# Moving the output projection's offset out of the attention's steps, into the second norm and the second product

## The chip, the cores and the metric

The kernel runs on one core of one Trainium2 chip, as one launch. The metric is the device time of that launch in microseconds (us). Five engines work side by side, each with its own queue of instructions: TensorE (PE; its weight loads are listed apart as PEld), VectorE (DVE), ScalarE (ACT), GpSimd (POOL) and SyncE (SP), which here issues every DMA. They wait for each other on semaphores.

## The reference

One transformer layer for 64 batches of 128 rows and 512 columns, 16 heads of 32, all in fp32. What matters here:

```python
x = _ln(src) * (1.0 + scale) + shift          # scale, shift from a time step
# q, k, v; scores + attention_bias; mask; softmax; ctx
x = x + (ctx @ Wo + bo)                       # bo: 512 values, the same for each row
h = _ln(x) * g2 + beta2
ff = _gelu2(h @ W1 + b1) @ W2 + b2
return x + ff
```

So `bo` enters twice: in the rows that the second norm turns into `h`, and in the residual `x` to which `ff` is added at the end.

## The kernel before, in words

The program has a short setup block and two long blocks. `attention_block` goes through the 64 batches one by one; a *step* `t` handles one batch in a software pipeline: the scores and the softmax of batch `t`, the transposes, the context and the output projection of batch `t-1`, the residual of batch `t-2`, the projections of later batches, and the first norm of still later ones. Two steps make a pair (`b` is 0 or 1); the norm's statistics stand in the steps with b = 0, called even steps here. Four pairs are one turn of a loop; the first and last pairs are written out. The order of the work on each engine is written by hand in that engine's `step` function, and semaphores are counted, so that each engine may run ahead or lag.

The order that matters here, on DVE in a steady step: the sum of scores and bias for two groups of heads (`scores`, L778), the residual add (`add_residual`: L804 adds the first norm's output to the output projection in PSUM, L806 adds `bo`, broadcast over the partitions in `bo_bc`), the negated mask (L794), one more score add, the first maximum (L783), `invert` of the previous batch's last group of heads (L789), and then the rest: maxima, the normalization of the first norm (L119), statistics, the split of the context (L68, L70). POOL multiplies the exponentials by the reciprocal (`normalize_p`, L657) for the last group, and PE transposes the result (L915, four at a time) once DVE has also added the next batch's scores. POOL's own step begins with the residual of the first norm (L126, L128). PE's output projection (L889 to L891 into `psD`) is the last piece of its step and releases L804.

A row block is stored to a DRAM buffer `resid` by SP when `bo_added` says that L806 is done. The second norm (`SecondNorm`) reads `resid` in groups of four batches (`load`, L205) into `r` (`r0` for the first group): `statistics` (L209), `spread` (the variance, L53 to L63), `root` on POOL, `normalize` (L224), transposes and splits. Group 0 is done at the end of the attention (`on.end` counts the last steps: -7 is step 57).

`feed_block` runs the up product for 16 groups, each with 8 units `j` (`up`), then the down product (`down`). In the first up group the weights are still split (`Weights`: sums on POOL L162, `high` on ACT L323, `low` on DVE L328). In each up unit PE does seven products; DVE drains them with five adds (L1356, L1359, L1363, L1368, L1373), ACT copies two of them (p1 at L1268, p5 at L1273) and applies the gate, and POOL makes further sums (L1183, L1184, L1191, L1193). L1363 frees the p1 copy for the next unit, and PE's product 5, the fourth of a unit, waits for that next copy. `early` and `late` on DVE hold the second norm's work for the groups ahead: for group n+2 the statistics stand in units 5 and 6, the rows are loaded in unit 3. In the down product the residual rows are read again from `resid` (`load_rd`), `b2` is broadcast into `b2_bc`, POOL replaces its second half by a difference (L1250), and the sums are drained with that offset.

Of the kernel before, what the change touches and what calls it, by code (L numbers as in the profile page):

```python
# [27 lines left out]
P = 128  # L28
# [9 lines left out]
DMA = 16  # L38
# [139 lines left out]
class SecondNorm:  # L178


    def __init__(self, nc, ctx, resid, ident, psX, NB, FF, r0, r, hTf, T):
        sb = lambda name, shape, dt=F32: ctx.enter_context(nc.sbuf_tensor(name, shape, dt))
        sem = lambda name: ctx.enter_context(nc.semaphore(name))
        DM = resid.shape[2]
        self.DM, self.CH, self.NB, self.ident, self.psX = DM, DM // P, NB, ident, psX
        self.rows = resid.rearrange("b s n -> s b n")
        self.r0, self.r, self.hTf, self.T = r0, r, hTf, T
        self.st, self.part, self.mean, self.ve = sb("st2", [P, NB, 6]), sb("part2", [P, 4, NB]), sb("mean2", [P, NB]), sb("ve2", [P, NB])
        self.rstd, self.expo, self.g2_c, self.be_c = sb("rstd2", [P, NB]), sb("expo2", [P, NB]), sb("g2_c", [P, self.CH]), sb("be_c", [P, self.CH])
        self.b1_c = sb("b1_c", [P, FF // P])  # L190
        self.r_in = sem("r_in")
        self.stored, self.rows_ready, self.turned_early = [sem(f"r_out{b}") for b in range(2)], sem("r_ready"), None
        self.cols_in, self.expo_ok, self.bn_done, self.part_done, self.var_ready, self.rstd_ready, self.hn_ready = (
            sem("cols_in"), sem("expo_ok2"), sem("bn_done2"), sem("part_done2"), sem("var_ready2"), sem("rstd_ready2"), sem("hn_ready"))
        self.xt_done, self.xt_copied, self.t_part, self.t_sums, self.t_hi, self.t_ready = (
            sem("xt_done2"), sem("xt_copied2"), sem("t_part"), sem("t_sums"), sem("t_hi"), sem("t_ready"))
# [9 lines left out]

    def statistics(self, dve, n, b):
        at_least(dve, self.r_in, (n + 1) * DMA)
        dve.bn_stats(self.st[:, b, :], self.of(n)[:, b, :]).then_inc(self.bn_done, 1)  # L209
# [323 lines left out]
def attention_block(nc, d, w, norm, ada_rows, resid, psD, bq_s, bk_c, bv_bc, bo_bc, raw_o, wo_in, second, weights):  # L533
# [7 lines left out]
    with ExitStack() as ctx:  # L541
# [27 lines left out]
        ctx_hi, ctx_split, o_done, bo_added = sem("ctx_hi"), sem("ctx_split"), sem("o_done"), sem("bo_added")  # L569
# [22 lines left out]
        def _(sp):  # L592
# [7 lines left out]
            def store(t, b):  # L600
                at_least(sp, bo_added, t + 1)
# [164 lines left out]
        def _(dve):  # L766
# [34 lines left out]
            def add_residual(t, q, slot, b):  # L801
# [3 lines left out]
                at_least(dve, r_ready, t + 1)  # L805
                dve.tensor_tensor(rout[:, b, :], rout[:, b, :], bo_bc[:, :], ALU.add).then_inc(bo_added, 1)  # L806

            def step(p, u, b, on):
# [55 lines left out]
                if on.end == -7:  # L864
                    for m in range(second.NB):
# [138 lines left out]
def feed_block(nc, d, norm, weights, places, resid, gated, psX, out):  # L1004
# [6 lines left out]
    with ExitStack() as ctx:  # L1011
# [16 lines left out]
        b2_in, bb_ready = sem("b2_in"), sem("bb_ready")  # L1028
# [65 lines left out]
        def _(sp):  # L1094
# [52 lines left out]
            def down(n, j, u, first):  # L1147
# [7 lines left out]
                if first and j == 1:  # L1155
                    sp.wait_ge(s_ready, 4)
                    sp.dma_start(b2_bc[:, :], d["b2"].rearrange("(a f) -> a f", a=1).to_broadcast([P, DM])).then_inc(b2_in, DMA)
# [13 lines left out]

            run(sp, up, down, before_down)
# [6 lines left out]
        def _(pool):  # L1179
# [60 lines left out]
            def down(n, j, u, first):  # L1240
# [7 lines left out]
                if first and j == 3:  # L1248
                    pool.wait_ge(b2_in, DMA)
# [101 lines left out]
        def _(dve):  # L1351
# [44 lines left out]
            def late(n, j, u, first):  # L1396
                if first:
                    if j == 0:
                        for b in range(NB):
# [7 lines left out]
                if has(n, 2):  # L1407
                    if first and j in (6, 7):
                        norm.statistics(dve, n + 2, 2 * (j - 6))
                        norm.statistics(dve, n + 2, 2 * (j - 6) + 1)  # L1410
# [137 lines left out]
def layer(nc, d, out):  # L1548
# [7 lines left out]
    with ExitStack() as whole:  # L1556
# [33 lines left out]
        halves = gu[:, :, :, :].rearrange("p (s t) q n -> p s (t q) n", s=2)  # L1590
        places = (gu, s1p, (p1c, p5c), rd, [gs0, gs1], [gbuf0, halves[:, 1, :, :], halves[:, 0, :, :], gbuf1], gbuf_x,
                  [t[:, :, :] for t in (c1, e2, e4, u2d, u3d, e5)], b2_bc)
        with ExitStack() as ctx:
# [8 lines left out]
            second.turned_early = [xin, adab]  # L1602
            raws = [(raw_a[:, :, :], first.xn[:, :, :].rearrange("p b (s n) -> p (b s) n", n=2 * P))]
# [31 lines left out]
```

## Time and profile before

| what | value |
|---|---|
| time, median of 3 runs | 2489.56 us (2488.66 to 2496.43) |
| the profiled execution's own time | 2495.35 us |
| its span, first to last instruction | 2493.6 us |
| mean granted TensorE clock, share of full speed | 0.985 |
| PE busy | 2366.6 us (95%) |
| PE weight loads (PEld) busy | 2223.3 us (89%) |
| DVE busy | 1788.9 us (72%) |
| ACT busy | 1330.7 us (53%) |
| POOL busy | 1815.8 us (73%) |

Matmuls are pipelined and their ends are modelled, so a busy PE is not PE at its peak; the weight loads show its short stalls better. The shares are averages over the attention (up to about 1122 us), the up product (to about 1840) and the down product. Idle time of an engine is listed in front of the instruction that ended it, with the instruction that released it.

### The profile page before, as it was taken

Reading aid. Unit: us, or ns where it says so; the run is one execution under the profiler, and the core shown is the slowest. Engines: PE = TensorE matmul, PEld = TensorE weight load, DVE = VectorE, ACT = ScalarE, POOL = GpSimd, SP = SyncE. Lnnn points to the kernel's source line nnn. Section 1 sums busy time; section 2 is a strip of 40 time slices with the busy share of each in tenths; the row PEclk is TensorE's granted clock in tenths of the full one; section 3 lists DMA queues with packets and bytes.
Section 4 is the critical chain, followed back from the end, with each engine's and each line's share of the span. In section 5 each row is a group of like instructions: output and inputs, shape, how many; then the busy total and the mean of one; then the engine's idle time right before and its main releaser. Section 6 shows DMA issues by size and latency. Waiting matters only on the chain.

```text
span 2493.6 us, 61283 instructions
## 1 busy us (share of the span) xinstructions
PE 2366.6 (95%) x21010; PEld 2223.3 (89%) x21010; DVE 1788.9 (72%) x2919; ACT 1330.7 (53%) x3663; POOL 1815.8 (73%) x1787
## 2 busy tenths in 40 slices
PE   4999999999999999976999999999989999999998
PEld 3888888888888888866999999999989999999998
DVE  4788777777878778766767676767567777777776
ACT  2666666666666666664555555555543343433332
POOL 3777777777777777776777777777897767666775
PEclk8999999999999999998999999999999999999999
DMA  7434444344443444323343434343365665556563
GB/s 239 129 124 125 133 138 133 118 128 134 137 135 120 130 136 143 104 76 104 136 156 143 160 143 151 145 156 144 143 224 173 191 188 184 180 185 189 173 191 127
DMA packets 288978, 372.26 MB, mean 149 GB/s; under 512 B 28544, under 2 KB 202752, under 8 KB 288768
## 3 DMA queue, kind: packets, MB, share of 16 engines
q1 hardware_dynamic: 288768, 369.57, 45.5%
q8 instruction: 118, 1.93, 0.3%
q14 instruction: 92, 0.75, 0.1%
HBM read 251.81 MB, written 117.70 MB: 148 GB/s over the span
## 4 chain that ended last, share of the span: by engine, by line
PE 49%; POOL 3%; DVE 1%; issue 1%; ACT 0%; DMA 0%; SPq 0%; DVEq 0%; POOLq 0%; ACTq 0%
PE up L1490 14%; PE up L1488 14%; PE up L1489 14%; PE turn L1488 2%; PE turn L1489 2%; PE turn L1490 2%; PE turn L244 1%; POOL raw L162 1%; POOL gu L1184 0%; POOL s1p L1191 0%; POOL gu L1183 0%; DVE wc L328 0%; POOL gu L1193 0%; DMA gu<-gated 0%; DVE st L209 0%
## 5 line engine op out<-in xcount | busy, mean ns | idle before, releaser
L1488 PE MATMUL up<-T,wc 128*128 128x256 f32 x1792 | 512.3, 286 | 31.8 <-DVE gu L1368 10.0
L1490 PE MATMUL up<-T,wc 128*128 128x256 f32 x1792 | 509.6, 284 | 0.0
L1489 PE MATMUL up<-T,wc 128*128 128x256 f32 x1792 | 506.8, 283 | 0.0
L657 POOL TENSOR_TENSOR s<-s,rinv 128x512 f32<-128x512 f32 x256 | 268.6, 1050 | 258.3 <-DVE rinv L789 258.0
L714 ACT ACTIVATE s<-s,nmx 128x128 f32<-128x128 f32 x1024 | 398.2, 395 | 29.3 <-DVE nmx L783 24.2
L1488 PEld LDWEIGHTS up<-T,wc 128*128 128x128 f32 x1792 | 340.9, 190 | 35.3 <-ACT p1c L1268 11.3
L1488 PE MATMUL up<-wc,gs 128*128 128x256 f32 x1280 | 360.3, 281 | 0.0
L1489 PE MATMUL up<-wc,gs 128*128 128x256 f32 x1280 | 360.2, 281 | 0.0
L1490 PE MATMUL up<-wc,gs 128*128 128x256 f32 x1280 | 360.2, 281 | 0.0
L650 POOL TENSOR_TENSOR bias<-bias,mneg 128x512 f32<-128x512 f32 x256 | 335.6, 1334 | 11.0 <-DVE mneg L794 11.0
L1489 PEld LDWEIGHTS up<-T,wc 128*128 128x128 f32 x1792 | 342.3, 191 | 0.0
L1490 PEld LDWEIGHTS up<-T,wc 128*128 128x128 f32 x1792 | 338.9, 189 | 0.0
L1451 DVE TENSOR_TENSOR gs<-gbuf,gs 128x768 fp32r<-128x768 f32 (+1 forms) x128 | 202.8, 1615 | 95.4 <-ACT gs L1328 95.4
L1451 DVE TENSOR_TENSOR gs<-gu,gs 128x768 fp32r<-128x768 f32 x126 | 200.1, 1624 | 78.7 <-ACT gs L1328 78.7
L1488 PEld LDWEIGHTS up<-wc,gs 128*128 128x128 f32 x1280 | 242.5, 189 | 0.0
L1489 PEld LDWEIGHTS up<-wc,gs 128*128 128x128 f32 x1280 | 242.3, 189 | 0.0
L1490 PEld LDWEIGHTS up<-wc,gs 128*128 128x128 f32 x1280 | 242.2, 189 | 0.0
L1183 POOL TENSOR_TENSOR gu<-gu,p5c 128x256 f32<-128x256 f32 x128 | 100.3, 783 | 136.5 <-ACT p5c L1273 115.2
L714 ACT ACTIVATION_READ_ACCUMULATOR s<-s,nmx 128x1 f32 x1024 | 197.8, 193 | 0.0
L778 DVE TENSOR_TENSOR s<-psS,bias 128x512 f32<-128x512 f32 x256 | 167.3, 675 | 25.8 <-PE psS L904 13.1
L915 PE MATMUL psS<-ident,s 128*128 128x128 f32 x1024 | 145.3, 276 | 29.9 <-POOL s L657 24.6
L783 DVE TENSOR_REDUCE nmx<-s 128x4 f32<-128x512 f32 x256 | 162.4, 675 | 0.1
(211 smaller groups left out, 6924.1 us busy)
## 6 DMA issues: line engine op xcount, KB each, us to landing
bias<-in_bias SPq DMA_DIRECT2D x128, 512.0 KB, 5.4
gated<-gu SPq DMA_DIRECT2D x128, 512.0 KB, 2.6
adab<-ada_rows SPq DMA_DIRECT2D x64, 512.0 KB, 5.3
gbuf<-gated SPq DMA_DIRECT2D x64, 512.0 KB, 3.8
gu<-gated SPq DMA_DIRECT2D x63, 512.0 KB, 3.9
xin<-in_x SPq DMA_DIRECT2D x32, 512.0 KB, 4.9
resid<-rout SPq DMA_DIRECT2D x64, 256.0 KB, 2.0
r<-resid SPq DMA_DIRECT2D x16, 1024.0 KB, 5.9
```

The lines of the kernel that those rows point to most:

```text
L162: ins = eng.tensor_tensor(at(to), at(a), at(b), op)
L650: pool.tensor_tensor(bias[:, b, heads, :], bias[:, b, heads, :], mneg[:, b, :].unsqueeze(1).to_broadcast([P, HG, S]), ALU.add).then_inc(bi ...
L657: pool.tensor_tensor(s[:, b, heads, :], s[:, b, heads, :], rinv[:, b, heads].unsqueeze(2).to_broadcast([P, HG, S]), ALU.mult).then_inc(pro ...
L714: last = act.activation(s[:, b, h, :], s[:, b, h, :], ACT.Exp, bias=nmx[:, b, h:h + 1], accum_out=sums[:, b, h:h + 1])
L778: dve.tensor_tensor(s[:, b, heads, :], psS[g][:, :, :], bias[:, b, heads, :], ALU.add).then_inc(score_ready, 1)
L783: dve.tensor_reduce(nmx[:, b, heads], s[:, b, heads, :], mybir.AxisListType.X, ALU.max, negate=True).then_inc(nmax_ready, 1)
L915: last = pe.transpose(psS[g][:, a, :], s[:, b, HG * g + a, :], ident[:, :])
L1183: pool.tensor_tensor(gu[:, s, 3, :], gu[:, s, 2, :], p5c[:, :], ALU.add).then_inc(c22_ready, 1)
L1451: dve.tensor_tensor(gs[s % 2][:, 1, ops, :], t[:, ops.start + 1:ops.stop + 1, :], gs[s % 2][:, 0, ops, :].bitcast(F32), ALU.subtract).then ...
L1488: pe.matmul(out_ap, sh, mh, start=start, stop=False)
L1489: pe.matmul(out_ap, sh, ml, start=False, stop=False)
L1490: return pe.matmul(out_ap, sl, mh, start=False, stop=stop)
```

## The change

The add of `bo` (L806) leaves the attention's step, and rows are stored to `resid` without `bo`. `SecondNorm` gets a method `add_bo`, which adds `bo` in place to one batch's rows of a loaded group, ahead of the statistics: for group 0 in step 57, for group 1 in unit 0 of the first up group, for group 2 in its units 6 and 7, and for the groups behind (group n+2 while group n is in the up product) two batches in unit 4 and two in unit 5. The statistics now wait for these adds. The first four use the broadcast that the setup loads; for the others SP loads `bo` again at the start of the feed block, into the place that later holds `b2`. For the residual, `bo` is loaded once more in the first down group, into a buffer that is free then (`c1`), and POOL adds it to `b2` once, ahead of the difference.

```diff
@@ SecondNorm
+    def add_bo(self, dve, n, b):
+        at_least(dve, self.r_in, (n + 1) * DMA)
+        dve.tensor_tensor(self.of(n)[:, b, :], self.of(n)[:, b, :], self.bo[not self.early(n)], ALU.add).then_inc(self.bo_added, 1)
+
     def statistics(self, dve, n, b):
-        at_least(dve, self.r_in, (n + 1) * DMA)
+        at_least(dve, self.bo_added, n * self.NB + (b + 1))
         dve.bn_stats(self.st[:, b, :], self.of(n)[:, b, :]).then_inc(self.bn_done, 1)
@@ attention_block: SP, DVE
             def store(t, b):
-                at_least(sp, bo_added, t + 1)
+                at_least(sp, r_ready, t + 1)
...
                 dve.tensor_tensor(rout[:, b, :], psD[0][:, :], norm.xres[:, slot, b, :], ALU.add).then_inc(r_ready, 1)
-                at_least(dve, r_ready, t + 1)
-                dve.tensor_tensor(rout[:, b, :], rout[:, b, :], bo_bc[:, :], ALU.add).then_inc(bo_added, 1)
...
                 if on.end == -7:
                     for m in range(second.NB):
+                        second.add_bo(dve, 0, m)
+                    for m in range(second.NB):
                         second.statistics(dve, 0, m)
@@ feed_block: SP
                     sp.wait_ge(s_ready, 4)
-                    sp.dma_start(b2_bc[:, :], d["b2"].rearrange("(a f) -> a f", a=1).to_broadcast([P, DM])).then_inc(b2_in, DMA)
+                    for t, name in ((b2_bc[:, :], "b2"), (c1.rearrange("p i n -> p (i n)"), "bo")):
+                        sp.dma_start(t, d[name].rearrange("(a f) -> a f", a=1).to_broadcast([P, DM])).then_inc(b2_in, DMA)
...
+            sp.dma_start(norm.bo[1], d["bo"].rearrange("(a f) -> a f", a=1).to_broadcast([P, DM])).then_inc(norm.bo_in, DMA)
             run(sp, up, down, before_down)
@@ feed_block: POOL, first down group
-                    pool.wait_ge(b2_in, DMA)
+                    pool.wait_ge(b2_in, 2 * DMA)
+                    pool.tensor_tensor(bb[:, :], bb[:, :], c1.rearrange("p i n -> p (i n)"), ALU.add).then_inc(bb_sum, 1)
+                    pool.wait_ge(bb_sum, 1)
                     pool.tensor_tensor(bb[:, H:], bb[:, H:], bb[:, 0:H], ALU.subtract).then_inc(bb_ready, 1)
@@ feed_block: DVE, late
                     if j == 0:
+                        dve.wait_ge(norm.bo_in, DMA)
+                        for b in range(NB):
+                            norm.add_bo(dve, n + 1, b)
                         for b in range(NB):
                             norm.statistics(dve, n + 1, b)
...
                     if first and j in (6, 7):
-                        norm.statistics(dve, n + 2, 2 * (j - 6))
-                        norm.statistics(dve, n + 2, 2 * (j - 6) + 1)
+                        for b in range(2):
+                            norm.add_bo(dve, n + 2, 2 * (j - 6) + b)
+                        for b in range(2):
+                            norm.statistics(dve, n + 2, 2 * (j - 6) + b)
+                    if not first and j in (4, 5):
+                        for b in range(2):
+                            norm.add_bo(dve, n + 2, 2 * (j - 4) + b)
                     if not first and j in (5, 6):
                         norm.statistics(dve, n + 2, j - 3)
@@ layer
+        second.bo[1] = b2_bc[:, :]
...
+            second.bo[0] = bo_bc[:, :]
```

## Rows read from the trace of the kernel before

**Rows 1.** Windows by stage: stretch, length, each engine's busy us (instructions), granted clock, DMA share, GB/s.

```profile
78.53:996.23 917.70, 890.78 (x8726) 778.48 (x8725) 731.54 (x1372) 590.20 (x2297) 681.75 (x588) 1.00 0.43 131
1127.90:1199.30 71.40, 53.41 (x377) 51.21 (x378) 50.25 (x88) 35.76 (x59) 53.00 (x60) 0.88 0.26 89
1199.30:1788.00 588.70, 588.70 (x4928) 588.70 (x4927) 379.73 (x814) 323.55 (x616) 451.57 (x573) 1.00 0.39 149
```

**Rows 2.** Groups of weight loads, 70 to 996 us: busy, mean ns | idle before, releasers.

```profile
L915 PEld LDWEIGHTS psS<-ident,s 128*128 128x128 f32 x896 | 99.5, 141 | 35.7 <-DVE s L778 24.5 <-issue 6.0 <-POOL s L657 5.1
```

**Rows 3.** Timeline of PE's weight loads, one pair: start, us, instruction, [idle before, releaser].

```profile
611.30 0.42 PEld L915 LDWEIGHTS psS<-ident,s 128*128 128x128 f32 x4 [1.11 <-DVE s L778]
...
627.36 0.42 PEld L915 LDWEIGHTS psS<-ident,s 128*128 128x128 f32 x4 [0.35 <-issue]
```

**Rows 4.** Timeline of DVE in the same pair, odd step, then even step.

```profile
606.36 0.69 DVE L804 TENSOR_TENSOR rout<-psD,xres 128x512 f32<-128x512 f32 x1 [1.24 <-PE psD L891]
607.09 1.55 DVE L806 TENSOR_TENSOR rout<-rout,bo_bc 128x512 f32<-128x512 f32 x1
608.57 0.21 DVE L794 TENSOR_SCALAR mneg<-mask 128x128 f32<-128x128 uint8 x1
...
623.28 0.69 DVE L804 TENSOR_TENSOR rout<-psD,xres 128x512 f32<-128x512 f32 x1 [1.57 <-PE psD L891]
624.01 0.69 DVE L806 TENSOR_TENSOR rout<-rout,bo_bc 128x512 f32<-128x512 f32 x1
624.62 0.22 DVE L794 TENSOR_SCALAR mneg<-mask 128x128 f32<-128x128 uint8 x1
```

**Rows 5.** Timeline of POOL in the odd step of that pair.

```profile
606.81 1.28 POOL L128 TENSOR_TENSOR xres<-xres,adab 128x512 f32<-128x512 f32 x1
610.14 1.04 POOL L657 TENSOR_TENSOR s<-s,rinv 128x512 f32<-128x512 f32 x1 [2.04 <-DVE rinv L789]
```

**Rows 6.** Timeline of DVE in step 58.

```profile
1020.15 1.30 DVE L794 TENSOR_SCALAR mneg<-mask 128x128 f32<-128x128 uint8 x1
```

**Rows 7.** Timeline of POOL in step 58.

```profile
1019.75 1.61 POOL L128 TENSOR_TENSOR xres<-xres,adab 128x512 f32<-128x512 f32 x1
```

**Rows 8.** Chain that ended last, first up group: start, us, engine, what it writes.

```profile
1132.80 2.39 DVE st L209 x4
...
1186.62 0.66 DVE st L209 x2
```

**Rows 9.** The page's groups of instructions: POOL's sum in the up units.

```profile
L1183 POOL TENSOR_TENSOR gu<-gu,p5c 128x256 f32<-128x256 f32 x128 | 100.3, 783 | 136.5 <-ACT p5c L1273 115.2
```

**Rows 10.** Timeline of DVE in one up group: units 4, 5 and 6.

```profile
1473.11 0.42 DVE L1359 TENSOR_TENSOR gu<-up,gu 128x256 f32<-128x256 f32 x1 [0.21 <-PE up L1490]
...
1479.59 0.42 DVE L1363 TENSOR_TENSOR gu<-up,p1c 128x256 f32<-128x256 f32 x1 [0.42 <-PE up L1490]
1480.31 0.42 DVE L1368 TENSOR_TENSOR gu<-up,gu 128x256 f32<-128x256 f32 x1 [0.30 <-PE up L1490]
...
1483.19 0.42 DVE L1359 TENSOR_TENSOR gu<-up,gu 128x256 f32<-128x256 f32 x1 [0.21 <-PE up L1490]
...
1486.51 0.41 DVE L1363 TENSOR_TENSOR gu<-up,p1c 128x256 f32<-128x256 f32 x1
```

**Rows 11.** Timeline of ACT in the same up group, unit 7.

```profile
1487.01 0.39 ACT L1268 ACTIVATE p1c<-up 128x256 f32<-128x256 f32 x1 [1.16 <-DVE gu L1363]
...
1488.95 0.39 ACT L1273 ACTIVATE p5c<-up 128x256 f32<-128x256 f32 x1 [0.54 <-PE up L1490]
```

**Rows 12.** The line L205, which loads a group's rows: time to landing.

```profile
DMA to landing us min/median/max: 5.4/5.9/8.1
```

**Rows 13.** DMA issues: the second offset's load, size, us to landing.

```profile
b_bc<-in_b SPq DMA_DIRECT2D x1, 256.0 KB, 4.0
```

**Rows 14.** Timeline of SP's queue in the same up group.

```profile
1467.64 0.53 SPq L205 DMA_DIRECT2D r<-resid  x1
```

**Rows 15.** Timeline of POOL in the first down groups: a sum of 128x512.

```profile
1891.26 1.30 POOL L1238 TENSOR_TENSOR rd<-rd,part_p 128x512 f32<-128x512 f32 x1
```

More of the change, by code:

```diff
@@ L194, in __init__ @@
             sem("cols_in"), sem("expo_ok2"), sem("bn_done2"), sem("part_done2"), sem("var_ready2"), sem("rstd_ready2"), sem("hn_ready"))
+        self.bo_in, self.bo_added, self.bo = sem("bo_in"), sem("bo_added"), [None, None]
         self.xt_done, self.xt_copied, self.t_part, self.t_sums, self.t_hi, self.t_ready = (
@@ L568, in attention_block @@
         pt_done, pt_copied, pv_done = sem("pt_done"), sem("pt_copied"), sem("pv_done")
-        ctx_hi, ctx_split, o_done, bo_added = sem("ctx_hi"), sem("ctx_split"), sem("o_done"), sem("bo_added")
+        ctx_hi, ctx_split, o_done = sem("ctx_hi"), sem("ctx_split"), sem("o_done")
         ident = norm.ident
@@ L1027, in feed_block @@
         g_out = [sem(f"g_out{i}") for i in range(4)]
-        b2_in, bb_ready = sem("b2_in"), sem("bb_ready")
+        b2_in, bb_sum, bb_ready = sem("b2_in"), sem("bb_sum"), sem("bb_ready")
         g_in = [sem(f"g_in{i}") for i in range(4)]
```

## The prediction

> **What bounds the kernel now.** The windows by stage come first [rows 1]: between 78.53 and 996.23 us the attention runs with TensorE (PE) at the full granted clock, busy 890.78 of 917.70 us; from 1199.30 to 1788.00 the up product keeps PE busy for 588.70 of 588.70 us; in between, 1127.90 to 1199.30, the first up group has it busy for only 53.41 of 71.40 us. So the attention and the up product are bound by PE apart from short stalls, and the first up group by something else.
>
> The next view is PE's weight loads by line, for the attention: one line, the transposes of the probabilities (L915), has 35.7 us of idle time in front of it [rows 2]. The timeline shows where: before the last four transposes of a step PE's loads sit idle for 1.11 us in odd steps and 0.35 us in even ones [rows 3]. There are 27 odd and 25 even rows of this kind between 80 and 995 us; most of the even ones are 0.18 to 0.35. The last release in time is POOL's normalization L657, which ends at 610.14 + 1.04 = 611.18, just before the load at 611.30 [rows 3, 5]; the view's name for the releaser, DVE L778, had ended earlier. POOL in turn had been idle for 2.04 us until DVE's reciprocal L789 [rows 5]. On DVE that reciprocal stands behind, in order: the residual add L804 (it starts when PE's output projection ends), the offset add L806, the negated mask L794, a score add and a maximum [rows 4]. So L806 lies on the loop PE, DVE, POOL, PE, which is what a PE-bound step still waits for.
>
> For the first up group I read the chain that ended last: it goes through DVE's statistics, once x4 and twice x2 (the second x2 piece at 1191.79) [rows 8].
>
> **What the change does, part by part.**
>
> *Even steps.* L804 starts at 623.28, L806 at 624.01, L794 at 624.62 [rows 4]. Without L806, L794 follows L804 directly, as it follows L806 now (0.61 us start to start): at 623.89, 0.73 us earlier. More than the 0.35 us stall, so this stall goes.
>
> *Odd steps.* Here L806 takes 1.55 us because POOL's residual L128 runs from 606.81 to 608.09 [rows 4, 5]: L806 ends 0.55 us behind it. Without L806, L794 would be ready at 606.36 + 0.61 = 606.97, in the middle of L128. In step 58 L794 itself met an L128: it began at 1020.15, lasted 1.30 us instead of 0.21, and ended 0.09 us after POOL did (1019.75 + 1.61 = 1021.36) [rows 6, 7]. So L794 will wait for L128 to end. If L128 stayed where it is, L794 would end at 608.18 instead of 608.78, only 0.60 us earlier, and 0.51 of the 1.11 us would stay. But L128 hangs on POOL's order behind DVE's even step, which moves 0.73 us forward, while PE's moves only by its own 0.25 to 0.35; relative to PE, L128 comes some 0.45 us earlier. The reciprocal then gains 0.60 + 0.45 = 1.05 us, and 0.05 us of stall remains.
>
> The Trainium skill, SBUF — State Buffer, section "Who interferes with whom", says that a VectorE instruction with at most one SBUF input and outside the two-port modes does not contend with GpSimd. Were L794 such an instruction, nothing would be left and the sum would be 27 x 0.05 = 1.4 us lower and the time 2467.6; the 1.30 us row speaks for a wait.
>
> Sum of steps 1 to 56: 35.7 - 27 x 0.05 = 34.3 us saved. Bounds: 35.7 at best; if L128 doesn't move, 35.7 - 27 x 0.51 = 22. What would be late next is PE itself: in both kinds of step DVE waits 1.24 to 1.57 us for PE in front of L804 [rows 4], so no DVE lag is carried from step to step.
>
> *End of the attention.* Step 57 loses its stall (1.1). At its end DVE does the first four offset adds for group 0, each 0.61 us (start to start, as 624.01 to 624.62) to 1.48 us (607.09 to 608.57): 2.4 to 5.9 in all, late for step 58, where an L806 of the slow kind goes (1.5): I take +0.9. Two more even stalls of 0.18 go (0.4), and the last row store starts one add earlier (0.7), with SP's weight loads queued behind it. In sum -1.3 (bounds -2 and +4).
>
> *First up group.* Four adds stand ahead of the x4 statistics and two ahead of each x2, all on the chain [rows 8]: 8 adds. Alone each costs 0.61; behind a whole POOL instruction of the kind seen in rows 5, 1.48. POOL's common instruction in this phase takes 0.78 us on average [rows 9] and POOL is busy 53.00 of 71.40 us there, 74% [rows 1]. So 0.61 + 0.78 x 0.74 = 1.19 us each, 9.5 us in all (bounds 4.9 and 11.8). I take the middle since neither DVE nor POOL is idle for long there.
>
> By the lock that the Trainium skill describes (same page, same section: the later of the two engines is blocked until the other's whole instruction ends) and with POOL always ahead, it would be 8 x (0.61 + 0.78) = 11.1 us, and the time 2470.6.
>
> DVE also waits there for the new offset load. SP issues it first in the block, at about 1128; DVE gets to it at 1132.7. The like load of the second offset landed 4.0 us after its issue [rows 13], so I cost the wait at nothing; if it came after 5.9 us, as the median load of rows does [rows 12], it would cost 1.3.
>
> *Up groups 1 to 13.* Each gets two adds in unit 4 and two in unit 5, in front of the sum that frees the p1 copy (L1363), with all of ScalarE's copies and PE's fifth product behind it. PE has no idle time to hide this, but DVE has slack: 588.70 - 379.73 = 209 us over 14 groups, 15 per group [rows 1]. In unit 5 L1363 waits 0.42 us for PE, and four waits of 0.30 to 0.21 follow up to 1483.19, another 1.0 [rows 10]: 1.4 us are taken up. Then comes unit 6, which has no adds and is late already: L1363 at 1486.51, ScalarE's copy at 1487.01 to 1487.40 after 1.16 us of waiting for it [rows 10, 11]. PE's product that needs this copy ended just before 1488.95 [rows 11] and lasts 0.72, so it began at about 1488.2: 0.75 us of slack. Two adds at 0.61 + 0.77 x 0.78 = 1.21 us (POOL is busy 451.57 of 588.70) make 2.4; less 1.4 and 0.75 leaves 0.2. The adds of unit 4 are ready when L1359 ends, 1473.53 [rows 10], and need the row load that SP issued at 1467.64 to 1468.17 [rows 14]; with a median landing of 5.9 us [rows 12] it is there at 1473.5 to 1474.1. That may add 0.1. I take 0.3 us a group, 13 x 0.3 = 4 us. Bounds: nothing; or 2 x 1.48 - 1.4 - 0.75 = 0.8, and 0.3 for the load, 14 us.
>
> *First down group.* POOL, on the chain there, gets one 128x512 add ahead of L1250's subtraction: 1.30 us alone [rows 15] and up to 2.1 if DVE is in the way; with its semaphore 1.5. The two offset loads wait behind nothing that is due.
>
> **Sum.** -34.3 - 1.3 + 9.5 + 4 + 1.5 = -20.6 us. The profiled execution took 2495.35 us (span 2493.6), 5.8 above the median of the runs, 2489.56; so 2474.7 in the profile and 2469 as a median.
>
> **Rivals.**
> 1. *The adds are hidden.* In the up groups DVE is idle 15 us a group; the attention gives everything. -35.7 - 2 + 4.9 + 0 + 1.3 = -31.5: 2458. Against it: POOL is busy three quarters of the time.
> 2. *The mask takes the add's place.* L794 waits for L128 in every odd step and L128 doesn't move. -22 - 1.3 + 15 = -8.3: 2481. For it: L794's 1.30 us row. Against: POOL's residual follows DVE's even step.
> 3. *The up groups fall behind, slower.* Place: L1363 in units 4 to 6 of groups 1 to 13, with the rows' load now wanted some 2.8 us earlier (1473.53, not 1476.33) and an in-order DVE waiting for it. From 1.9 us a group, (34.3 + 1.3 - 9.5 - 1.5) / 13, nothing is gained. If all four adds cost 1.48 with only 1.4 taken up and 0.75 of slack, 3.8 a group: 13 x 3.8 = 49, and 2489.6 - 24.6 + 49 = 2514. For it: the longest landing, 8.1 us [rows 12]. Against: the median of 5.9 and DVE's idle time.
>
> **How the numbers follow.** The forecast has 0.54 (its own range 2463 to 2477), the hidden adds 0.18, the mask 0.14, the up groups 0.08 (0.05 of it slower), and 0.06 is left for mixtures. The range of 2457 to 2484 takes in the first two rivals. A difference of 0.3%, 7.5 us, is about what can be told from no change: below 2482.1 is faster. The forecast, the hidden adds and half of the rest give 0.82 for faster; 0.12 same; 0.06 slower.
>
> **What would show it.** Right: steps of the attention 15.7 to 15.8 us apart, odd and even alike, the idle time before L915's loads under 5 us instead of 35.7; in odd steps L794 of 0.7 us or more; the first up group longer by 9.5 us (71.40 to about 81), PE idle in the up groups about 4 us. Wrong: odd steps that still wait half a microsecond for L657; an up group of over 43 us with PE waiting for L1363's successor; DVE waiting for DMA at the start of the up product.

## The result, and the profile after

The changed kernel takes 2486.73 us (median of 17 runs, 2478.86 to 2492.30); the kernel before, timed in turn with it, 2489.79 us (17 runs, 2487.59 to 2497.63). The ratio is 0.9976 with an interval of 0.9965 to 0.9987: some 3 us less by the medians and 6 by the ratio, both inside the 0.3% that was called no change, and above the predicted range. The profiled execution took 2488.94 us (span 2487.1), 6.4 less than the one of before.

Windows by stage of the kernel after: stretch, length, busy us of PE, PEld, DVE, ACT, POOL (instructions), granted clock, DMA share, GB/s. Lines of the changed kernel are numbered 6 to 20 higher than before: the residual add L804 is L810 and the mask L794 is L800; the probabilities' transposes L915 are L921; the sums L1363 and L1359 are L1373 and L1369; the p1 copy L1268 is L1278; the row adds are L211, the statistics L215.

```profile
80.58:966.56 885.98, 883.07 (x8725) 780.80 (x8724) 687.47 (x1315) 583.85 (x2294) 680.42 (x587) 1.00 0.44 136
...
1095.74:1173.17 77.43, 53.71 (x377) 51.71 (x377) 57.03 (x97) 35.94 (x59) 55.71 (x60) 0.85 0.25 85
1173.17:1747.80 574.63, 561.77 (x4669) 558.85 (x4669) 413.09 (x831) 309.82 (x584) 442.83 (x543) 1.00 0.39 145
```

Against [rows 1], steps 1 to 56 of the attention fell from 917.70 to 885.98 us, and the first up group grew from 71.22 (to the next group's first transposes, at 1199.12) to 77.43. The third line is the news: PE, which had no idle time in the up groups before, is now busy for 561.77 of 574.63 us. Thirteen whole up groups, from the first transposes of one to those of the group 13 later, went from 546.98 to 563.69 us: 42.08 us a group became 43.36.

In the attention the stall is gone, as one group of weight loads (steps 1 to 56; busy, mean ns | idle before) and one odd step show, on DVE and then on POOL:

```profile
L921 PEld LDWEIGHTS psS<-ident,s 128*128 128x128 f32 x896 | 100.2, 141 | 2.3 <-issue 0.9 <-POOL s L663 0.5
```

```profile
590.20 0.69 DVE L810 TENSOR_TENSOR rout<-psD,xres 128x512 f32<-128x512 f32 x1 [1.58 <-PE psD L897]
590.81 0.34 DVE L800 TENSOR_SCALAR mneg<-mask 128x128 f32<-128x128 uint8 x1
...
589.77 1.29 POOL L128 TENSOR_TENSOR xres<-xres,adab 128x512 f32<-128x512 f32 x1
```

The 35.7 us of [rows 2] are 2.3. In the odd step L128 now begins 0.43 us ahead of the residual add, where it began 0.45 behind it [rows 4, 5], and the mask ends 0.09 us after L128: it does wait for it, but that costs 0.13 us, not 0.5.

What was gained there is lost in the up groups. One of them, units 4 to 6, on DVE (start, us, instruction, [idle before, releaser]):

```profile
1455.68 1.29 DVE L211 TENSOR_TENSOR r<-r,b_bc 128x512 f32<-128x512 f32 x2
1456.89 0.42 DVE L1373 TENSOR_TENSOR gu<-up,p1c 128x256 f32<-128x256 f32 x1
...
1460.76 2.24 DVE L211 TENSOR_TENSOR r<-r,b_bc 128x512 f32<-128x512 f32 x2
1462.92 0.68 DVE L215 BATCH_NORM_STATS2 st<-r 128x6 f32<-128x512 f32 x1
1463.52 0.40 DVE L1373 TENSOR_TENSOR gu<-up,p1c 128x256 f32<-128x256 f32 x1
...
1464.51 1.41 DVE L278 TENSOR_TENSOR T<-hTf,T 128x768 fp32r<-128x768 f32 x1
...
1467.51 0.43 DVE L53 TENSOR_TENSOR part<-st 128x4 f32<-128x4 f32 x1
1467.86 0.16 DVE L54 TENSOR_TENSOR part<-st 128x4 f32<-128x4 f32 x1
1467.93 0.71 DVE L55 TENSOR_TENSOR part<-st 128x4 f32<-128x4 f32 x1
...
1470.28 0.42 DVE L1373 TENSOR_TENSOR gu<-up,p1c 128x256 f32<-128x256 f32 x1
```

POOL beside the second pair, PE behind unit 6, and the waits of the up groups (engine, line <- releaser: us in total, times, longest):

```profile
1461.56 0.89 POOL L1191 TENSOR_TENSOR gu<-gu,p5c 128x256 f32<-128x256 f32 x1 [0.26 <-ACT p5c L1283]
1462.40 1.19 POOL L1192 TENSOR_TENSOR gu<-gu,p5c 128x256 f32<-128x256 f32 x1
```

```profile
1471.23 0.38 PE L1506 MATMUL up<-T,wc 128*128 128x256 f32 x1 [0.88 <-ACT p1c L1278]
```

```profile
ACT p1c L1278 <- DVE gu L1373: 48.6, 25, 2.5
...
PEld up L1506 <- ACT p1c L1278: 15.8, 14, 1.7
```

The pair of adds in unit 4 takes 1.29 us, the one in unit 5 2.24, while two of POOL's sums beside it take 0.89 and 1.19 us instead of 0.78 [rows 9]. Behind them DVE waits for PE no more until the group ends: the waits of [rows 10] are gone, the sum of unit 6 stands at 1470.28, 36.38 us after the group's first transposes (1433.90) instead of 34.77 before (1486.51 in [rows 10], transposes at 1451.74), and PE stands still until ScalarE has copied p1 behind it: 15.8 us in front of that product, nearly all of the 16.7 that the 13 groups are longer.

### The profile page after: what moved, and what is told of

The parts are those of the page before. It is cut to its first block, busy times and chain, and to the rows that moved or that the text cites. A ratio compares the mean times of both kernels' runs of the same rounds, so it can differ in the third digit from the quotient of the medians.

```text
span 2487.1 us, 61311 instructions
## 1 busy us (share of the span) xinstructions
PE 2366.4 (95%) x21010; PEld 2231.6 (90%) x21010; DVE 1790.5 (72%) x2919; ACT 1328.2 (53%) x3663; POOL 1839.4 (74%) x1788
## 4 chain that ended last, share of the span: by engine, by line
PE 45%; POOL 4%; DVE 4%; issue 2%; ACT 1%; DMA 0%; SPq 0%; DVEq 0%; POOLq 0%; ACTq 0%
PE up L1506 12%; PE up L1508 12%; PE up L1507 12%; PE turn L1506 2%; PE turn L1507 2%; PE turn L1508 2%; POOL raw L162 1%; PE turn L250 1%; POOL gu L1191 1%; DVE st L215 1%; POOL gu L1192 0%; POOL s1p L1199 0%; DVE r L211 0%; DVE part L60 0%; DVE gu L1373 0%
## 5 line engine op out<-in xcount | busy, mean ns | idle before, releaser
L1469 DVE TENSOR_TENSOR gs<-gbuf,gs 128x768 fp32r<-128x768 f32 (+1 forms) x128 | 196.9, 1564 | 98.6 <-ACT gs L1338 98.0
L1191 POOL TENSOR_TENSOR gu<-gu,p5c 128x256 f32<-128x256 f32 x128 | 107.7, 842 | 132.8 <-ACT p5c L1283 89.8
L1338 ACT ACTIVATE gs<-gbuf 128x768 fp32r<-128x768 f32 x64 | 54.1, 846 | 192.9 <-PE up L1508 192.9
```

The source lines that it names most:

```text
L1191: pool.tensor_tensor(gu[:, s, 3, :], gu[:, s, 2, :], p5c[:, :], ALU.add).then_inc(c22_ready, 1)
L1338: act.activation(gs[s % 2][:, 0, RAW, :], t[:, 1:4, :], ACT.Copy).then_inc(s_hi, 1)
L1469: dve.tensor_tensor(gs[s % 2][:, 1, ops, :], t[:, ops.start + 1:ops.stop + 1, :], gs[s % 2][:, 0, ops, :].bitcast(F32), ALU.subtract).then ...
```

## The experiments

Most of the text below is about one number, the period of an up group, so here is a table of the profiled executions: the 13 up groups, the first up group (from PE's first product to the next group's transposes), the rest up to the start of PE's last product, and the median of the runs with the ratio to the kernel before timed beside it.

| kernel | 13 up groups, us | first | rest | median, us | ratio |
|---|---|---|---|---|---|
| before | 546.98 | 71.05 | 737.41 | 2489.79 | |
| after | 563.69 | 77.24 | 740.22 | 2486.73 | 0.9976 (0.9965 to 0.9987) |
| attention only | 562.05 | 70.56 | 737.44 | 2474.58 | 0.9941 (0.9922 to 0.9960) |
| the same, padded | 547.80 | 70.88 | 731.11 | 2456.59 | 0.9863 (0.9835 to 0.9891) |
| narrow adds, same layout | 546.70 | 71.55 | 739.58 | 2467.59 | 0.9898 (0.9870 to 0.9925) |
| up groups' adds out | 547.12 | 76.87 | 739.74 | 2471.40 | 0.9936 (0.9914 to 0.9957) |
| statistics for adds | 547.79 | 76.23 | 732.31 | 2472.06 | 0.9930 (0.9905 to 0.9956) |
| sum first | 565.28 | 77.06 | 740.61 | 2485.51 | 0.9981 (0.9964 to 0.9997) |
| unit 4's adds only | 547.71 | 77.09 | 733.46 | 2465.73 | 0.9902 (0.9877 to 0.9928) |
| unit 5's adds only | 549.01 | 76.81 | 732.28 | 2468.40 | 0.9919 (0.9893 to 0.9945) |
| two rows at once | 554.74 | 75.88 | 739.76 | 2476.14 | 0.9923 (0.9903 to 0.9942) |
| offset in PSUM | 557.93 | 73.70 | 738.92 | 2471.69 | 0.9923 (0.9904 to 0.9942) |
| in PSUM, wait where needed | 549.29 | 74.22 | 739.96 | 2471.91 | 0.9898 (0.9881 to 0.9915) |

The rest moves between 731 and 741 us, between kernels that are nearly alike there, and PE waits no longer where it takes more. Its down groups have one of two lengths: in four executions ("the same, padded", "statistics for adds" and the two with one pair of adds) each of them takes 39.42 us, with PE's weight loads 117.3 ns apart; in the other nine, before and after among them, 39.87 us and 118.7 ns; the granted clock of that stretch reads 1.00 in all of them. What sets this was not found. It is in the medians too, so the stages are the better measure.

### The attention alone

From the kernel before, the offset's add is taken out of the attention, and nothing is put elsewhere.

```diff
                 dve.tensor_tensor(rout[:, b, :], psD[0][:, :], norm.xres[:, slot, b, :], ALU.add).then_inc(r_ready, 1)
-                at_least(dve, r_ready, t + 1)
-                dve.tensor_tensor(rout[:, b, :], rout[:, b, :], bo_bc[:, :], ALU.add).then_inc(bo_added, 1)
```

> The kernel before with the offset add left out of the attention's steps and put nowhere else (the rows go without that offset, so this part of the computation is missing); the up and down products are those of before. Theory (the attention gives what was forecast, and the up groups take it back): steps of 15.7 to 15.9 us, weight loads of the probabilities' transposes idle under 5 us instead of 35.7, step 58 shorter than 18.5 us, up groups of 42.05 us with PE never idle; in all 34 to 37 us below before, some 2453 to 2456 us. Rival (the attention gives back part of its gain at its own end, so that less than half of it is left at the start of the up product): less than 18 us below before, over 2471 us.

Measured: 2474.58 us, far from the forecast and on the side of the rival. But the attention had given what it should (steps 1 to 56 in 886.91 us); the loss stood in the up groups, which have no adds here at all. Two successive groups (columns as in the windows above), what PE waited for in all of them, and DVE where the first of the two passes into the second:

```profile
1293.70:1335.76 42.06, 42.06 (x355) 42.06 (x354) 25.53 (x55) 22.42 (x43) 32.19 (x41) 1.00 0.41 150
1335.76:1379.92 44.16, 42.27 (x355) 42.03 (x353) 29.20 (x63) 23.68 (x45) 32.28 (x41) 1.00 0.38 143
```

```profile
PEld turn L244 <- DVE r L224: 11.8, 6, 2.6
```

```profile
1332.79 0.41 DVE L1361 TENSOR_TENSOR gu<-up,p1c 128x256 f32<-128x256 f32 x1
1334.79 0.42 DVE L1366 TENSOR_TENSOR gu<-up,gu 128x256 f32<-128x256 f32 x1 [1.58 <-PE up L1488]
1336.86 0.42 DVE L1371 TENSOR_TENSOR gu<-up,gu 128x256 f32<-128x256 f32 x1 [1.65 <-PE up L1488]
```

Every second group is 2 to 4 us longer. The loop over up groups holds two groups, so this is once a turn. Groups 1 to 12 run in it, in six turns with five jumps back, and there are five such groups. DVE stands still for 1.58 and 1.65 us between instructions that follow each other at once in the kernel before, although PE, which the view names, works on without a break until 1336.36 and only then waits, for the rows' normalization that stands behind the pauses. The DMA queues of two groups (kind: packets, MB, share) show what else came then:

```profile
q14 instruction: 5, 0.04, 0.1%
```

Five packets of instructions of about 8 KB in two groups; two of them start at 1332.73 and 1335.13, just ahead of the two pauses. In the same stretch of the kernels before and after there is none.

### The same, with DVE's program shifted

The last run of the study, told here: twelve small statistics, whose results are overwritten, in the first up group of the kernel with the attention alone.

```diff
                     if j == 0:
+                        for m in range(12):
+                            dve.bn_stats(norm.st[:, m % NB, :], norm.of(n + 1)[:, m % NB, 0:8])   # and a semaphore
                         for b in range(NB):
                             norm.statistics(dve, n + 1, b)
```

> Left out, as in the run with the attention alone: the offset is added nowhere but in the second product's own sum of before. The same kernel, with 12 statistics of 128x8 put into DVE's program ahead of the loop over up groups (in unit 0 of the first up group; their results are overwritten): they move the code of the loop by 12 instructions and their waits and do nothing in the loop. Theory C (the loop read its code again at every turn because of where it lay): no reading of code inside the loop, 42.05 us in every group, 15 us less than without them, 2458 to 2463 us. Rival D (it came of the missing adds): every second group 44 to 46 us, 2474 to 2477 us as without them.

Measured: 2456.59 us, and each group alike (windows, then the only DMA queue of two groups):

```profile
1289.85:1331.90 42.05, 42.05 (x354) 42.05 (x353) 27.56 (x59) 23.10 (x44) 32.33 (x41) 1.00 0.40 150
1331.90:1373.96 42.06, 42.06 (x355) 42.06 (x354) 27.54 (x59) 23.08 (x44) 32.28 (x41) 1.00 0.40 150
```

```profile
q1 hardware_dynamic: 5664, 12.59, 39.9%
```

So the attention's part of the prediction holds, the time that it is worth arrives (33 us by the medians; PE's first product of the up groups starts at 1091.70 us, where it started at 1128.07), and the 14 us by which the up groups of the run before were longer (562.05 against 547.80) were the place of the loop in DVE's program. Adding twelve instructions made the kernel faster. That the packets are DVE's own program is concluded from DVE's pauses and from this run; the view doesn't name an engine.

### The same layout with narrow adds

Meant to tell the same two theories apart with the changed kernel's own instructions: no adds in up groups 2 to 15, and the other twelve on 8 columns.

```diff
-        dve.tensor_tensor(self.of(n)[:, b, :], self.of(n)[:, b, :], self.bo[...], ALU.add)
+        dve.tensor_tensor(self.of(n)[:, b, 0:8], self.of(n)[:, b, 0:8], self.bo[...][:, 0:8], ALU.add)
```

> Left out: the offset in up groups 2 to 15, and in groups 0 and 1 it reaches only the first 8 columns: each of those 12 adds is there as an instruction, in its place and with its waits, but 128x8 instead of 128x512. It is the run with the attention's adds alone, with the code of DVE placed as in the run that leaves out only the up groups' adds. Theory C (the run with the attention alone lost 15 us because DVE's loop over two up groups read its code again at every turn, by where the loop lies in DVE's program): no reading of code inside the loop, every group 42.05 us, 2459 to 2464 us. Rival D (those 15 us come of the early end of the attention or of the missing adds themselves, and not of the place of the code): every second group 44 to 46 us again, 2473 to 2478 us.

Measured: 2467.59 us (2457.74 to 2471.81), above the range, with 739.58 us in the rest; but 42.05 or 42.06 us in each group and no packet of instructions in the loop behind its first turn. The stage decides for theory C. Its first up group, 71.55 us against 76.87 in the next run, whose adds are whole, prices that stage's adds at 5.3 us.

### The up groups' adds out

```diff
-                    if not first and j in (4, 5):
-                        for b in range(2):
-                            norm.add_bo(dve, n + 2, 2 * (j - 4) + b)
```

> The changed kernel without the adds in units 4 and 5 of up groups 1 to 13 (the rows of groups 3 to 15 go without the offset in the second norm). Theory (these adds cost PE 1.2 to 1.3 us in each of 13 groups): up groups of 42.05 us instead of 43.2, the stretch of the up product 16 to 17 us shorter, and the time 16 us below the changed kernel, about 2470 us. Rival (the up product got longer by something else, the code or the transfers): groups stay above 42.8 us and the time within 6 us of the changed kernel.

Measured: 2471.40 us, and PE has no wait in the 13 groups:

```profile
1170.41:1717.53 547.12, 547.12 (x4578) 547.12 (x4578) 358.49 (x768) 300.03 (x572) 419.64 (x533) 1.00 0.40 150
```

So 16.6 of the 16.7 us come with the adds, and not from the attention or the rest of the change. This run takes out their work, their wait for the rows and what they do to POOL at once; the next ones tell these apart.

### Statistics in the adds' place

Each row add of the up groups becomes a `bn_stats` over the same 128x512 (its result is overwritten): the same number of DVE instructions, in the same place, with the same waits, and 0.6 us each; but it reads one operand.

> The changed kernel with each add in units 4 and 5 of up groups 1 to 13 replaced by one more statistics instruction on the same rows (about 0.61 us on DVE, one operand in SBUF, never seen to wait for POOL; the rows of groups 3 to 15 go without the offset). It waits for the rows as the add does. Theory A (the adds cost PE time because they and POOL wait for each other): two of them in unit 5 cost 1.2 us and are nearly taken up by DVE's idle time, PE idle at most 0.3 us a group, groups of 42.05 to 42.4 us, about 2470 to 2474 us. Theory B (DVE's own time in unit 5 is too much, whoever else runs): PE idle about 0.9 us a group, groups of about 43.0 us, 2483 to 2487 us. Theory C (the rows' load is wanted too early in unit 4): as B, with DVE waiting for DMA.

Measured: 2472.06 us:

```profile
1173.80:1721.59 547.79, 547.23 (x4578) 546.81 (x4577) 388.97 (x821) 301.02 (x572) 420.22 (x533) 1.00 0.40 150
```

DVE has as many instructions as after the change (821 against 820 in 13 groups) and costs PE 0.8 us instead of 16.7. It is not the amount of work, and not the rows, which are wanted as early here; DVE is busy for 408.03 us there after the change, 19 more, and POOL for 435.81, 16 more: each add lengthens itself and its neighbour.

### The sum ahead of the adds

```diff
                 u2_u3(k, j % 4)
-                late(n, j, u, first)
                 c11(k, j % 4)
+                late(n, j, u, first)          # in all but the first up group
```

> The changed kernel whole, with one order changed on DVE in the up groups behind the first: the sum that frees the p1 copy comes ahead of the second norm's adds, statistics and variance of its unit, not behind them. Theory (PE waits for that copy and for nothing else that the adds delay): the sum starts as PE's product ends, no waits of PE for the p1 copy in unit 7, groups of 42.05 to 42.3 us, 13 to 16 us below the changed kernel, 2470 to 2474 us. Rival (DVE is short of time over the whole group, so what moves behind becomes late next: the other two sums, or the normalized rows before PE's transposes): PE waits 0.5 us or more a group elsewhere, groups of 42.6 us or more, 2479 us or more.

Measured: 2485.51 us, nothing gained. The sum that frees p1 now comes in time, and the rows' normalization behind it is late instead; in groups 2 to 13 PE waits for that:

```profile
PEld turn L250 <- DVE r L230: 17.9, 12, 1.6
```

DVE is late as a whole through units 5 to 7; in both orders what is put last pays.

### One pair at a time

> Left out: the addition of the offset to rows 2 and 3 of up groups 2 to 15 (the pair of adds in unit 5); the pair in unit 4 stays. Theory A (an add and POOL's instructions exclude each other, and only the pair of unit 5 meets a busy POOL): the pair of unit 4 runs in POOL's pause, 1.3 us for two, and is paid back before unit 5, so the groups keep a period of 42.05 to 42.3 us; 2470 to 2475 us. Rival B (it is only the amount of work put on DVE, wherever it stands): half of the adds cost half of the 16.7 us, period 42.7; 2477 to 2480 us.

> Left out: the addition of the offset to rows 0 and 1 of up groups 2 to 15 (the pair of adds in unit 4); the pair in unit 5 stays. Theory A: this pair meets POOL's two adds of the gated sums and takes 2.2 us, the sum L1373 behind it comes late and PE's first product of the next unit but one waits, as with both pairs: period 42.9 to 43.3 us; 2480 to 2486 us. Rival B (amount of work only): half of the loss, 2477 to 2480 us, the same as with unit 4's pair alone.

Measured: 2465.73 and 2468.40 us, 42.05 and 42.1 us a group. Both theories of these expectations fell: neither does one pair carry the loss, nor does each carry half. A group of each, DVE, unit 4's pair and then unit 5's:

```profile
1406.76 1.85 DVE L211 TENSOR_TENSOR r<-r,b_bc 128x512 f32<-128x512 f32 x2 [0.26 <-DMA r<-resid]
```

```profile
1409.76 1.48 DVE L211 TENSOR_TENSOR r<-r,b_bc 128x512 f32<-128x512 f32 x2
```

Unit 4's pair takes 1.3 us in most groups and 1.85 in five, and either is paid back before unit 6: the sum there comes 34.77 us after the transposes, as before. Unit 5's pair takes 1.48 us, not 2.24. It starts 26.75 us after the transposes, 0.1 us earlier than in the group shown of the kernel after. The difference comes by way of POOL: there unit 4's pair has held up POOL's sum beside it (1.05 us instead of 0.74), so that the POOL sum L162 that runs under unit 5's first add ends at 27.40, and here at 27.09. That lets the second add start at 27.56, ahead of POOL's next sum, which begins at 27.66 in both, and POOL pays; after the change it starts at 27.87 and waits. That sum of POOL in the group shown here:

```profile
1410.66 1.19 POOL L1196 TENSOR_TENSOR gu<-gu,p5c 128x256 f32<-128x256 f32 x1 [0.57 <-ACT p5c L1288]
```

With unit 5's pair alone the sum of unit 6 comes at 35.3 us in ten groups, and PE waits for less than 0.1 us. In two, the group shown among them, it comes at 35.9, because one of the small instructions in front of it (L58) takes 0.78 us instead of 0.16, and there PE waits 0.62 us (1.2 in all). So there is about 0.5 us of room, from 34.8 to 35.3, and what goes beyond is paid one to one: after the change the sum comes at 36.38 in the group shown, and PE's weight load waits 1.09. One pair stays in the room; the two together, the first one pushing POOL's sums against the second, do not.

### Two rows in one instruction

```diff
+        rows = self.of(n)[:, b:b + 2, :]
+        dve.tensor_tensor(rows, rows, self.bo[1].unsqueeze(1).to_broadcast([P, 2, self.DM]), ALU.add)
```

> Nothing left out. In up groups 2 to 15 the two adds of a unit are one instruction of 128x1024 (the offset read twice through a stride of zero) instead of two of 128x512; same place, same amount of data, half as many instructions. Theory A (DVE and POOL exclude each other for whole instructions and take turns, so that each add can have to sit out one instruction of POOL): unit 5's pair waits once instead of twice, 1.3 to 1.9 us instead of 2.24, the sum L1373 of unit 6 comes 0.4 to 0.9 us earlier and most of PE's wait of 0.9 to 1.1 us a group goes: period 42.1 to 42.8 us, 2470 to 2480 us. Rival B (the amount of data, or the waits around the adds): period 43.2 to 43.4 us as after the change, 2483 to 2489 us.

Measured: 2476.14 us, 13 groups in 554.74: 9.0 of the 16.7 us come back. The pair of unit 5:

```profile
1410.79 1.62 DVE L217 TENSOR_TENSOR r<-r,b_bc 128x1024 f32<-128x1024 f32 x1
```

The same data in half as many instructions takes 1.62 us instead of 2.24. It fits engines that wait for each other by whole instructions; the amount of data didn't change.

### The offset in PSUM

The unused halves of two PSUM banks hold the offset during the up groups, so that a row add reads one operand from SBUF and one from PSUM. PE's product 6 goes into one of these banks; in this kernel it waits for the sum that stands behind the adds, so that the two never meet there (no run tries it without).

```diff
-        up_bank = [bank(f"up{i}") for i in range(6)]
+        up_bank = [bank(f"up{i}") for i in range(2)]
+        pair = ctx.enter_context(nc.psum_tensor("up23", [P, 2, 512], F32))
+        up_bank += [pair[:, 0, :], pair[:, 1, :]] + [bank(f"up{i}") for i in (4, 5)]
+        offset, bo_split = pair[:, :, H:], sem("bo_split")
...
+                        dve.tensor_copy(offset, two(b2_bc[:, :])).then_inc(bo_split, 1)   # once, unit 0
...
-                freed = {..., 6: (u2_ready, k), ...}
+                freed = {..., 6: (c11_ready, k), ...}
```

> Nothing left out. The offset lies in the unused halves of PSUM banks 2 and 3 during the up groups (copied once by DVE), so each row add from group 1 on reads one operand from SBUF and one from PSUM; PE's product 6 waits for the sum L1373 instead of L1366 of the unit before. Theory A (DVE and POOL exclude each other only where an instruction of DVE reads two operands from SBUF): the adds take 0.6 to 0.7 us each, unit 5's pair 1.3 instead of 2.2, the groups go at 42.05 to 42.6 us and the first up group is 2 to 4 us shorter than after the change; 2467 to 2474 us. Rival B (amount of work), or PE's new wait: groups stay at 43 us or more, 2484 to 2490 us.

Measured: 2471.69 us, the period 42.79. The pair of unit 5 with POOL beside it, and what PE still waits for (groups 2 to 12):

```profile
1369.45 1.28 DVE L214 TENSOR_TENSOR r<-r,up 128x512 f32<-128x512 f32 x2
...
1370.36 0.74 POOL L1197 TENSOR_TENSOR gu<-gu,p5c 128x256 f32<-128x256 f32 x1 [0.56 <-ACT p5c L1289]
1371.06 0.74 POOL L1198 TENSOR_TENSOR gu<-gu,p5c 128x256 f32<-128x256 f32 x1
```

```profile
PEld up L1515 <- DVE gu L1379: 8.3, 11, 1.5
```

Same add, same place, same amount, and the same writes to SBUF; 1.28 us instead of 2.24, and POOL's sums at 0.74. The Trainium skill, SBUF — State Buffer, section "Who interferes with whom", says that a VectorE instruction with two SBUF inputs contends with a GpSimd instruction that reads SBUF, and one with at most one, outside the two-port modes, doesn't: these rows and the run with the statistics agree. Nearly all that is left of the loss is this kernel's own new wait.

### The offset in PSUM, with the wait where it is needed

```diff
-                    at_least(pe, *freed[i])
+                    at_least(pe, *((c11_ready, k) if i == 6 and j in ((1, 7) if first else (0, 5, 6)) else freed[i]))
```

(with product 6 back to L1366's sum in `freed`)

> Nothing left out. The kernel with the offset in PSUM, but PE's product 6 waits for the sum L1373 of the unit before only in the units that follow row adds (units 1 and 7 of the first up group, units 0, 5 and 6 of the others), and for L1366 as before in the rest. Theory: the 0.74 us a group that were left there are the wait of unit 7's product 6 for a sum that stands behind the spread of the statistics; without it the groups go at 42.05 to 42.15 us and the kernel is 8 to 10 us faster than with the wait, 2460 to 2465 us. Rival: another wait in units 5 to 7 takes its place (p1c behind the same sum, as after the change), period 42.5 us or more, 2467 to 2472 us.

Measured: 42.13 us a group (42.93 in the first two), 13 groups in 549.29, as the theory says; 2471.91 us in the median (2462.68 to 2472.39), above its range and in the rival's, with 739.96 us in the rest. The period decides against the rival, which has 42.5 or more. By the ratio, 0.9898 (0.9881 to 0.9915), it is some 25 us faster than the kernel before, and its interval lies wholly below the change's. By the stages it is the best complete version of this study.

## Why the prediction was wrong, step by step

- **The attention's steps.** Predicted -34.3, measured -31.7 us. The mechanism held in both kinds of step: L128 did move ahead of DVE, by 0.88 us instead of the 0.45 taken, and the idle time before the transposes fell to 2.3 us (1.4 predicted). That is 0.9 of the 2.6 us missed. The other 1.7 are in the weight loads themselves, which are busy for 2.3 us longer (780.80 against 778.48), less 0.6 of idle time saved at other lines; why they are busy for longer was not traced.
- **The end of the attention.** Predicted -1.3, measured -2.5: step 57 -1.1 (16.82 to 15.73), step 58 +1.5 (18.52 to 20.06, taken as +0.9), the remainder -2.9.
- **The first up group.** Predicted +9.5, measured +6.2 (71.22 to 77.43). Its three groups of adds took 4.13, 2.37 and 2.21 us, 1.09 each against 1.19; 2.5 us of the 8.7 were covered, so the chain of [rows 8] was not tight throughout. In the kernel with the offset in PSUM and the wait where it is needed the same eight adds take 5.04.
- **Up groups 1 to 13: this is the step that failed.** Predicted +4 with a bound of 14 (0.3 us a group), measured 16.7 (1.28). Place and chain were as told: the sum L1363 of unit 6, ScalarE's copy, PE's product; a group of over 43 us with PE waiting there is a sign of being wrong that the prediction named. Two terms of its sum were mis-sized.

  First, the slack behind unit 6. It was taken as 0.75 us, from when a product ended (1488.95). It was 0.5: in the same trace the weight load that needs the copy starts at 1487.91, with the copy done at 1487.40, and the run with unit 5's pair alone shows the same 0.5 us of room.

```profile
1487.91 0.19 PEld L1488 LDWEIGHTS up<-T,wc 128*128 128x128 f32 x1
```

Second, a term put at nothing without a reason: the delay makes instructions that the change doesn't touch meet POOL. In the group shown above L278 takes 1.41 us where it takes 0.97 before, and the seven small instructions from L53 to L63 take 2.77 us from the first to the sum behind them (1467.51 to 1470.28) instead of 2.26 (1400.14 to 1402.40 in the trace of before). Together that is 0.95 of the 1.6 us by which the sum is later; the prediction had 2.4 - 1.4 = 1.0 us there. 1.6 - 0.5 = 1.1 us is what PE waits in that group. The bound, two adds at the slowest price seen, left out both.

The price of unit 5's pair, 2.4 us, came near the 2.24 measured, but by luck. Alone the pair takes 1.48 us; it takes 2.24 because unit 4's pair, costed at 0.1 us only for its load, holds POOL up by 0.3 us and so puts the second add behind one of POOL's sums. Each pair alone is nearly free (0.7 and 2.0 us over 13 groups); both cost 16.7. The rows' load was not the trouble: DVE waited 2.0 us for it in the up groups in all, in 4 waits.

- **The first down group.** Predicted +1.5. Everything behind the 13 groups, to the end of the span, is 750.27 us against 747.46, +2.8. PE's last wait in the first down group ends 132.9 to 133.3 us behind the 13 groups in the three executions without POOL's new add (before, and the attention alone in both forms), and 134.2 to 134.7 in nine with it (leaving out the one with the sum first, whose 13 groups end otherwise): some 1.4 us, which agrees with the forecast. The rest of the 2.8 was not traced.
- **The rivals.** The third named the place of the loss, with 1.9 us a group as the point at which nothing is gained. The loss measured 1.28, two thirds of the way there: the chance of 0.08 was too small, and the part of it between the forecast and that point smaller still, though it is where the time fell. The mask did take the add's place, and it cost almost nothing.

In sum: -31.7 - 2.5 + 6.2 + 16.7 + 2.8 = -8.5 us from step 1 on; the stretch ahead of step 1, which the change doesn't touch, ended 2.05 us later in this execution (78.53 to 80.58), which leaves the 6.5 us between the two spans.

## What to carry to other kernels

Work moved off a step's path onto another engine's free time must be summed over all that is moved there: two pieces that are each nearly free can cost together, because the first can hold up another engine, here POOL by 0.3 us, and so put the second behind that engine's instruction instead of ahead of it. Slack is read from where the waiting engine starts its next piece, here the weight load, not from where that piece ends. A DVE instruction's price beside a busy POOL depends on where its operands lie, so an add with an operand in PSUM is cheaper than the same add between two SBUF tiles. And when an edit that should win loses a fixed amount once per turn of a loop, look at the instruction packets of the DMA queues before doubting the edit: the code of the loop may only have moved.

## What the runs showed of the hardware

- A loop of DVE can read its code again at each turn, by its place alone: 5 packets of about 8 KB (0.96 MB in 117 packets over the whole run) and 2 to 4 us per turn of two groups in one kernel, none in the same loop twelve instructions further on; 14 us of 2475. The Trainium skill, Runtime: NRT & Kernel Launch, section "Instruction fetch mechanics", says that a taken branch to a target outside the window held in the engine forces a transfer before execution goes on; the pauses at the loop's end fit that.
- Small instructions pay as well as large ones when DVE and POOL read SBUF at once: a 128x4 add of 0.16 us took 0.71 behind one of POOL's sums (L55 above).
- Reading PSUM in one instruction across the halves of two banks cost a row add nothing: 0.64 us each (1.28 for two), where the add between SBUF tiles took 0.65 in POOL's pause (1.29 for two).
